# GpSimd takes over the clamp of the weight decoding in a fused attention and gated-layer kernel

## The diff under test

GpSimd does the clamps, by a list of its own: none before the waits for `bo` and for x by tokens, seven ahead of the first addition of `bo`, one ahead of the second, ten ahead of the third root. The lists of ACT and DVE are new, q's second weights are loaded ahead of the first codes, there are 56 instead of 70 warming products, and the first head normalisation stands behind `gather(3)`.

```diff
-WARM_START = 70
+WARM_START = 56
@@
     def dve_steps(self):
-        return [(u, step) for u in range(len(UNITS)) for step in ("clamp", "join", "scale")]
+        return [(u, step) for u in range(len(UNITS)) for step in ("join", "scale")]
+
+    def pool_steps(self):
+        return [(u,) for u in range(len(UNITS))]
@@
+    def clamp(self, pool, u):
+        aside = self.aside(u)
+        pool.wait_ge(self.bent, self.bends(u, "a", len(CHAIN_A) - 1))
+        self.nc.gpsimd.tensor_scalar(aside, aside, *CLAMP, ALU.max, ALU.min).then_inc(self.clamped, 1)
+
     def dve_step(self, dve, u, step):
         to, aside = self.place(u), self.aside(u)
-        if step == "clamp":
-            dve.wait_ge(self.bent, self.bends(u, "a", len(CHAIN_A) - 1))
-            self.nc.vector.tensor_scalar(aside, aside, *CLAMP, ALU.max, ALU.min).then_inc(self.clamped, 1)
-        elif step == "join":
+        if step == "join":
@@
 FILLS = {
     'act': [
-        22, 6, 6, 6, 3, 1, 1, 1, 7, 2, 1, 2, 3, 2, 5, 3, 2, 5, 1, 4, 3, 4, 0, 0,
+        20, 6, 8, 6, 3, 1, 2, 1, 6, 2, 1, 3, 0, 4, 3, 3, 4, 5, 3, 2, 6, 1, 0, 0,
     ],
     'dve': [
-        0, 0, 0, 0, 0, 0, 0, 2, 0, 0, 1, 0, 0, 0, 1, 0, 1, 0, 2, 2, 0, 0, 0, 2, 0, 0, 0, 2, 0, 0, 1, 0, 3, 0,
-        0, 0, 1, 4, 0, 0, 0, 0, 2, 0, 0, 0, 0, 0, 0, 1, 1, 3, 2, 3, 0, 3, 3, 2, 4, 2, 0, 5, 1, 0,
+        0, 0, 0, 0, 0, 0, 0, 0, 0, 2, 0, 0, 0, 0, 0, 0, 0, 0, 1, 0, 0, 0, 1, 2, 0, 1, 0, 2, 0, 0, 0, 0, 2, 1,
+        0, 0, 0, 0, 0, 3, 0, 0, 0, 0, 0, 0, 0, 0, 0, 0, 3, 2, 0, 2, 4, 0, 0, 0, 3, 3, 2, 0, 2, 0,
+    ],
+    'pool': [
+        0, 7, 1, 0, 0, 10, 0,
     ],
 }
@@
+            load_wqk(2)
             deq.load_codes(sp, 0)
-            load_wqk(2)
@@
+            fill = filler("pool", deq.pool_steps(), lambda *step: deq.clamp(pool, *step))
+
+            fill()
             pool.wait_ge(bo_loaded, 16)
             pool.wait_ge(tok_loaded, 16)
             for t in range(QT):
+                fill()
                 nc.gpsimd.tensor_tensor(y[:, t], y[:, t], bo[:], ALU.add).then_inc(bo_added, 1)
             for n in range(2 * QT):
+                fill()
                 root(n)
@@
             reduce_scores(6)
-            normalise_heads(0)
             reduce_scores(7)
             gather(3)
+            normalise_heads(0)
             merge(3)
```

## The program it belongs to

```python
x = layernorm(x + attention(x))            # q, k, v, out projections with biases, causal softmax
Wg, Wu, Wd = (CODE[q] * absmax for each block of 64)   # 16 fixed values in CODE
g = x @ Wg.T
u = x @ Wu.T
out = layernorm(x + (silu(g) * u) @ Wd.T)
```

## Baseline

| | before |
|---|---|
| time, median of 3 runs | 167.34 us (166.67 to 186.56) |
| profiled execution: its time | 166.4 us |
| profiled execution: span, slowest core | 164.6 us |
| PE busy | 145.6 us (88%) |
| ACT busy | 121.9 us (74%) |
| DVE busy | 113.0 us (69%) |
| POOL busy | 11.6 us (7%) |
| clamps on DVE (L131), 18 of them | 13.9 us |
| chain that ended last: gate and up products (L641) | 31% |
| the same: transfer of scales | 14% |

### Profiler output for the unedited kernel

The page is one execution under the profiler, slowest core; times in us unless marked ns, Lnnn a source line. Parts: engine busy times, 40 slices in busy tenths (PEclk is TensorE's granted clock), DMA queues, the critical chain, the costliest instruction groups (busy, mean ns, idle before and its releaser), DMA issues.

```text
span 164.6 us, 2665 instructions; the slowest of 8 cores (162.0 to 164.6 us)
## 1 busy us (share of the span) xinstructions
PE 145.6 (88%) x1070; PEld 103.7 (63%) x1070; DVE 113.0 (69%) x152; ACT 121.9 (74%) x116; POOL 11.6 (7%) x31
## 2 busy tenths in 40 slices
PE   7979798789985889999499999999999999999920
PEld 7866686655454566553199767766687666878400
DVE  2136999993598989458781999069958953991462
ACT  3059994989929988689979999999997999800000
POOL 8500000000600000000130000000000000000021
PEclk9999999999999999999959999999999999999995
DMA  5999999999999998002997154502444410000011
GB/s 144 192 268 303 365 173 288 342 231 226 340 331 305 315 333 316 13 4 100 260 296 285 40 184 178 191 0 88 140 175 174 112 79 0 0 0 0 2 64 64
DMA packets 7787, 28.47 MB, mean 173 GB/s; under 512 B 992, under 2 KB 992, under 8 KB 7520
## 3 DMA queue, kind: packets, MB, share of 16 engines
q1 hardware_dynamic: 7776, 28.32, 56.8%
HBM read 27.79 MB, written 0.52 MB: 172 GB/s over the span
## 4 chain that ended last, share of the span: by engine, by line
PE 53%; DMA 14%; SPq 13%; DVE 9%; ACT 6%; issue 3%; POOL 1%; POOLq 0%; DVEq 0%; ACTq 0%
PE ps_s L641 31%; DMA scales<-absmax 14%; PE ps_o L648 13%; SPq L101 4%; PE ps_o L613 4%; ACT side L125 3%; SPq L265 3%; PE ps_s L567 3%; SPq L293 2%; DVE red L393 2%; ACT w_a L125 2%; PE ps_s L571 2%; PE ps_x L624 1%; SPq L108 1%; DVE inverses L431 1%
## 5 line engine op out<-in xcount | busy, mean ns | idle before, releaser
L125 ACT ACTIVATE side<-side 128x1536 f32<-128x1536 f32 (+1 forms) x54 | 64.4, 1192 | 0.8
L641 PE MATMUL ps_s<-xt,w_a 128*128 128x256 f32 (+1 forms) x144 | 27.1, 348 | 1.1 <-ACT xt L363 1.1
L641 PEld LDWEIGHTS ps_s<-xt,w_a 128*128 128x128 f32 x144 | 24.0, 205 | 5.5 <-issue 2.2
L125 ACT ACTIVATE side<-w_a 128x768 f32<-128x768 int32 (+1 forms) x11 | 11.1, 1007 | 13.1 <-DMA w_a<-q_codes 10.0
L514 DVE TENSOR_TENSOR hid<-ps_s,silu_g 128x256 f32<-128x256 f32 x14 | 5.9, 421 | 19.9 <-ACT silu_g L370 11.5
L393 DVE TENSOR_REDUCE red<-ps_s 128x12 f32<-128x1536 f32 x8 | 14.0, 1752 | 1.6 <-PE ps_s L571 1.5
L138 DVE SCALAR_TENSOR_TENSOR w_a<-w_a,scales 128x768 f32<-128x768 f32 (+1 forms) x11 | 12.9, 1172 | 2.7 <-DMA scales<-absmax 2.6
L641 PE MATMUL ps_s<-xt,w_c 128*128 128x256 f32 x64 | 14.5, 379 | 0.0
L359 ACT ACTIVATE pt<-ps_s 128x1536 f32<-128x1536 f32 x8 | 11.6, 1446 | 3.7 <-PE ps_s L571 3.7
L641 PEld LDWEIGHTS ps_s<-xt,w_c 128*128 128x128 f32 x64 | 12.2, 190 | 3.4 <-issue 1.9
L131 DVE TENSOR_SCALAR side<-side 128x1536 f32<-128x1536 f32 (+1 forms) x18 | 13.9, 772 | 0.0
(11 more groups left out here) (80 smaller groups left out, 210.6 us busy)
## 6 DMA issues: line engine op xcount, KB each, us to landing
scales<-absmax SPq DMA_DIRECT2D x10, 768.0 KB, 4.8
w_a<-q_codes SPq DMA_DIRECT2D x8, 384.0 KB, 13.6
scales<-absmax SPq DMA_DIRECT2D x8, 384.0 KB, 13.8
w_c<-q_codes SPq DMA_DIRECT2D x4, 768.0 KB, 11.8
w_a<-q_codes SPq DMA_DIRECT2D x3, 768.0 KB, 23.3
w_d<-q_codes SPq DMA_DIRECT2D x3, 768.0 KB, 11.1
wqk<-w_qk SPq DMA_DIRECT2D x8, 256.0 KB, 8.4
wv<-w_t SPq DMA_DIRECT2D x1, 1024.0 KB, 13.3
```

What stands on the lines that cost most here:

```text
L125: self.nc.scalar.activation(to, of, ACT.Prelu, bias=bias, scale=scale, alpha=slope).then_inc(self.bent, 1)
L641: done = nc.tensor.matmul(gate_up_bank(j)[:, matrix, cols], slots(j)[:, start:start + P], xt[:, k, cols], start=k == 0, stop=k == KT - 1)
```

## Timing with the edit

Slower: a run takes 33.3% more time than it did.

The changed kernel takes 223.62 us (median of 4 runs, 222.48 to 226.37) against 167.8 us before (median of 4, 166.67 to 186.56). The ratio is 1.333, 95% interval 1.319 to 1.348. The profiled execution took 222.74 us, with a span of 220.9 us on its slowest core. Medians are over all runs, while ratios compare only the runs in which no die was slowed.

A forecast was written before the change was run, and what follows sets the result against it. It took GpSimd's first clamp, behind the token transfer, to stall PE, DVE and ACT in attention: 42.1 + 1.3 + 0.96 + 0.95 gives 45.3 against 20.53, +24.8; less 2.16, 2 and 1, plus 1.5: about +21, so 188.5 us, between 181 and 196.

The forecast's parts named there:

- The first clamp starts near 42.1 us, when the tokens have landed.: Attention: GpSimd's first clamp, behind its waits for output bias and x by tokens, starts near 42.1 us; DVE's was at 17.12.
- A clamp of 768 columns takes about 1.3 us on GpSimd.: Attention: length of one GpSimd clamp of 768 columns, about 1.3 us, estimated from its 1.28 us addition over 512.
- The third evacuation of q comes 24.8 us late.: Attention, DVE: evacuation behind unit 0's clamp, join and scaling comes at 45.3 us against 20.53, +24.8; PE's next scores need it.
- About 5.2 us come back in attention, and 1.5 go to TensorE at the lower clock.: Attention: DVE's 2.16 us scales wait, departing clamps about 2, tail about 1 come back; PE, restarting after idleness, loses about 1.5.
- the prediction had 21: Whole kernel: net loss of about +21 us, from the late evacuation in attention, less what comes back, plus PE's lower clock.
- The lighter DVE in the gated layer is worth nothing, as PE sets it.: Gated layer: PE runs without gaps and sets the time, so fewer DVE clamps there change it by nothing.
- the clamps that leave DVE as a gain: Attention: some of the eight clamps of 0.55 us that leave DVE come back as time, about 2 us.

## Review

### Why the time came out at 223.6 us and not at 188.5

The main cause is in two places, and each is shown by undoing it alone. Seven of GpSimd's clamps stood in program order behind a wait for x by tokens, a transfer that lands at 41 us and that they don't use: with these seven ahead of the wait the kernel took 197.65 us, 26.0 less. And in the gated layer DVE's joins and scalings, when they meet one of GpSimd's clamps, are held nearly to its end (5.44 us instead of 1.75): with the ten late clamps back on DVE the kernel took 195.53 us, 28.1 less. With both edits it took 169.64 us, and with all clamps on DVE 169.38, so what is left of the change costs about 2 us. 26.0 + 28.1 + 2.1 is 56.2 of the 55.8 to 56.4 us lost (by the two medians of the kernel before, 167.8 and 167.27); by ratios it is 15.5%, 16.4% and 1.1% of the kernel before, 33.0 of 33.3%.

Point by point:

- *The first clamp starts near 42.1 us, when the tokens have landed.* Right: 41.35.
- *A clamp of 768 columns takes about 1.3 us on GpSimd.* Too low by half: 2.77, and 5.36 for 1536, against 0.55 and 0.95 on DVE. The prediction estimated it from an addition of two tensors over 512 columns (1.28 us, 2.5 ns a column); the clamp, one tensor and two operations, takes 3.5 ns a column. The Trainium skill, page "GPSIMD Engine Reference", section "Engine selection", calls one-input work on GpSimd roughly line-rate; here the clamp took 5.6 times as long as on DVE (5.36 against 0.95 us), and the measurement decides.
- *The third evacuation of q comes 24.8 us late.* It came 26.0 us late (46.53 against 20.53).
- *About 5.2 us come back in attention, and 1.5 go to TensorE at the lower clock.* The gated layer started 24.6 us late (107.14 against 82.52), so 1.4 us came back in all, where these terms give 3.7. By the run that undid it, this part is 26.0 us where the prediction had 21. TensorE did lose its clock after it fell idle near 22 us: 0.50 granted from 30 to 50 us, the 1.2 GHz level. What that cost by itself wasn't separated; the 1.5 rests on no row.
- *The lighter DVE in the gated layer is worth nothing, as PE sets it.* This is the step that failed: a term put at nothing that measured 28.1 us. PE set the pace there only as long as DVE kept up. DVE wasn't lighter: its 20 joins and scalings of 1536 columns took 61.1 us instead of 35.1. The products of silu and up (`hid`) stand behind them in DVE's program, PE waited 15.7 us for those and 4.8 us for the normalised tokens, and behind the long gaps it ran at a granted clock of 0.50 (four down products 3.78 us, otherwise 1.88). From the first gate product to the end it took 113.8 us instead of 82.1: 20.9 us more of idle PE and 10.8 us more for the same products.

That it is this blocking and not the wait for a slow result: with all clamps on DVE and ten useless clamps of GpSimd on a tile of their own, for which nobody waits, the kernel took 205.88 us instead of 169.38, and DVE instructions of 0.95 and 1.76 us took 5.94 and 5.50. So blocking alone, without any wait, is enough for a loss of that size; part of these 36.5 us may come from DVE's own ten clamps there, which the changed kernel doesn't have and which took 20.2 us instead of 9.5. With a wait for GpSimd of 6.3 us a unit and no long GpSimd instruction it took 183.74 us, with all joins and scalings of 1536 columns at 1.76 us. A wait alone would thus have been worth about half of the 28.1 us at most, and in the changed kernel DVE waited for no clamp in that layer. How blocking and a wait would share the loss in between wasn't separated.

The Trainium skill, page "SBUF — State Buffer", section "SBUF: two separate sides", describes a port pair of DVE and GpSimd that is an exclusive lock for the whole instruction, whoever starts first, and counts DVE instructions with two SBUF inputs among those that need it against a GpSimd instruction that reads SBUF. The trace agrees in who holds whom: a join started 0.2 us after a clamp took 5.44 us, a clamp started during a join took 6.33 instead of 5.36, and a reduction from PSUM beside a clamp kept 1.74 us. It differs on the whole instruction: joins ended 0.3 us behind the clamp with 1.75 us of work of their own, so they were let in about 1.4 us before its recorded end, and the measurement decides. That the place where the two meet is a port is the page's account; the runs show only who is held, and how long.

The prediction had both engines' lists in view for attention, where it priced the clamps that leave DVE as a gain, and never asked what ten GpSimd instructions of some microseconds do to their neighbour in the stage behind.

### What to carry to other kernels

Work moved to an idle engine has three prices: what it costs there (measure it with the same operation), what stands ahead of it in that engine's program, and what it holds while it runs. Here clamps behind an unrelated wait cost 26 us, and ten GpSimd clamps on a private tile, whose results nobody used, cost 36.5 us through DVE. If GpSimd must share elementwise work, put it beside DVE work that reads PSUM (the reduction of scores kept its 1.74 us), and look whether DVE's mean durations change before counting its instructions as saved.

### What the runs showed of the hardware that wasn't expected

- Length makes little difference to a blocked instruction: one column took 3.72 us instead of 0.16 beside a clamp. It came back 1.3 us before the clamp's recorded end (112.38 against 113.68). Joins came back 0.3 us after the clamp's end with 1.75 us of work of their own, so they too began about 1.4 us before it: by the trace the clamp stops holding such instructions back about 1.4 us before its end.
- DVE's own clamp, one SBUF input at 0.62 ns a column, was blocked to the end: it took 5.94 us and ended 0.8 us after the GpSimd clamp beside it (115.78 against 114.97).
- The blocking goes both ways and doesn't need a long GpSimd instruction. A GpSimd operation on one column took 0.55 us while DVE was idle (six in a chain 3.71 us) and up to 2.21 us beside DVE's joins and scalings of 1536 columns; DVE's own instructions of that size kept their 1.76 us.
